# Gated linear attention in a fused kernel: the next block's feature chain moves into the output stage of the block in front

**Profile.** How to read it: one execution, slowest core, us unless ns; L and a number is a source line. 1 busy time by engine, 2 the same in 40 slices (tenths; PEclk the granted TensorE clock), 3 DMA queues, 4 the chain that set the end, 5 groups by cost and what they waited for, 6 DMA issues and landing times. The chain is left out here.

```text
span 1188.6 us, 10274 instructions
## 1 busy us (share of the span) xinstructions
PE 1067.3 (90%) x3644; PEld 620.6 (52%) x3644; DVE 475.2 (40%) x956; ACT 278.6 (23%) x555; POOL 229.3 (19%) x254
## 2 busy tenths in 40 slices
PE   4889897999979999999998999997987439898998
PEld 2435443544437766667744444444333238774775
DVE  4585756535321111111015442302678726763000
ACT  2213131450001111111111111114663412343000
POOL 1111111100630000000024556321364410000000
PEclk9898899999989999999999999999897659999999
DMA  9600000030467666667343012000033354332440
GB/s 357 261 0 1 1 1 0 1 151 1 163 239 207 209 204 210 209 215 216 93 161 114 25 46 71 1 1 9 0 139 145 142 205 146 102 103 76 125 158 18
DMA packets 52659, 134.38 MB, mean 113 GB/s; under 512 B 5328, under 2 KB 21712, under 8 KB 49792
## 3 DMA queue, kind: packets, MB, share of 16 engines
q1 hardware_dynamic: 42448, 106.12, 26.9%
q0 software_dynamic: 5664, 18.35, 4.5%
q10 hardware_dynamic: 4496, 9.26, 2.1%
HBM read 95.69 MB, written 38.28 MB: 113 GB/s over the span
## 5 line engine op out<-in xcount | busy, mean ns | idle before, releaser
L1031 PE MATMUL ps<-arena 128*128 128x256 f32 (+1 forms) x768 | 170.7, 383 | 8.0 <-DVE arena L1101 8.0
L1031 PEld LDWEIGHTS ps<-arena 128*128 128x128 f32 (+1 forms) x768 | 140.5, 183 | 41.9 <-issue 15.6
L2026 PE MATMUL ps<-arena,xnt 128*128 128x256 f32 x448 | 102.6, 386 | 4.1 <-DVE arena L2183 2.8
L1113 DVE TENSOR_TENSOR arena<-ps,arena 128x256 f32<-128x256 f32 (+1 forms) x48 | 20.3, 424 | 203.6 <-ACT arena L1072 203.6
L2026 PEld LDWEIGHTS ps<-arena,xnt 128*128 128x128 f32 x448 | 86.3, 194 | 20.3 <-issue 5.8
L1150 POOL DMA_INDIRECT arena<-expert_out,small x32 | 34.3, 1071 | 279.5 <-DMA expert_out<-arena 270.5
L1046 PE MATMUL ps<-arena 128*128 128x512 f32 (+1 forms) x192 | 85.1, 592 | 0.0
L718 PE MATMUL ps<-xnt,arena 128*128 128x512 f32 (+1 forms) x192 | 83.5, 592 | 0.0
L1624 PE MATMUL ps<-arena 128*128 128x512 f32 x128 | 67.7, 676 | 12.3 <-DVE rows L1668 9.8
L718 PEld LDWEIGHTS ps<-xnt,arena 128*128 128x128 f32 (+1 forms) x192 | 34.6, 181 | 46.7 <-issue 46.6
L418 PE MATMUL ps<-arena 128*128 128x512 f32 x128 | 57.3, 596 | 1.3 <-ACT arena L362 1.3
(11 more groups left out here) (303 smaller groups left out, 1454.7 us busy)
## 6 DMA issues: line engine op xcount, KB each, us to landing
xnt<-in_chunks_dram SPq DMA_DIRECT2D x48, 512.0 KB, 3.5
arena<-in_w_expert_dram SPq DMA_DIRECT2D x16, 1408.0 KB, 6.2
arena<-in_w_expert_dram SPq DMA_DIRECT2D x16, 768.0 KB, 5.3
rows_kept<-rows SPq DMA_DIRECT2D x4, 2050.0 KB, 6.9
expert_in<-arena SPq DMA_DIRECT2D x1, 8192.0 KB, 33.5
arena<-expert_in SPq DMA_DIRECT2D x64, 128.0 KB, 6.5
expert_out<-arena ACTq DMA_DIRECT2D x16, 512.0 KB, 6.6
rows<-in_x_dram SPq DMA_DIRECT2D x4, 1024.0 KB, 15.9
```

What stands on the lines that cost most here:

```text
L1031: mm = pe.matmul(ps[0:FROWS[m], up_bank[p][m], h * CAP:(h + 1) * CAP], w[:, j, lo:lo + FROWS[m]], k.xet[p][:, j, :], start=(j == 0), stop= ...
L2026: mm = pe.matmul(bank((what, i))[:, hh * SEL:(hh + 1) * SEL], chunk(what, i)[:, j, hh * P:(hh + 1) * P], ht[:, j, :], start=(j == 0), stop ...
```

**Old kernel.**

| what | value |
|---|---|
| median of 3 runs | 1193.08 us |
| lowest and highest | 1186.43 and 1194.52 us |
| the profiled execution | 1190.39 us, of it 1188.6 us span |
| mean granted clock of TensorE | 0.949 |

**Computes.**

```python
xn = layernorm(x)                        # eps 1e-5, no weights
q  = silu(xn @ Wq.T) * 32 ** -0.5        # 32 wide
k  = sigmoid(xn @ Wk.T)                  # 32 wide
gf = log_sigmoid(-k)                     # exp(gf) is the decay, per key column
for t in range(2048):                    # state S: 32 x 512
    S    = exp(gf[t])[:, None] * S + k[t][:, None] * xn[t][None, :]
    o[t] = q[t] @ S
go  = o @ Wog.T + xn @ Wig.T             # two 512 x 512 projections
rms = o * rsqrt(mean(o * o) + 1e-5) * g_weight
x   = x + rms * go * sigmoid(go)
# the next layer starts with layernorm(x): the "second normalise" below
```

**Patch.** VectorE's list for each n becomes: mask, copy, state steps, `row_stats(n + 2)`, `post(n, 0)`, `features(n + 1)`, `post(n, 1..3)`, `normalise_rows(n + 2)`. TensorE computes qk(n + 1) between `project_out(n, 0)` and `turn(n, 2)`, ScalarE takes its sigmoids between `sg_out(n, 0)` and `ot_out(n, 2)`, Pool runs `prefixes(n + 1)` ahead of the second normalise's `rsqrt`. The second normalise of blocks 0 to 2 goes from VectorE to ScalarE (`ln2`, an Identity activation with scale and bias; Pool computes the bias); that of block 3 stays on VectorE.

At the start, block 0's x comes in four loads of 256 KB, and its layernorm runs tile by tile (`first_rows`), as do its transposes. Only the first 144 columns of the constants are loaded on ScalarE's queue; the rest follows x on SP's. The zero fill's source is written before, not after, the first statistics.

```diff
@@ tasks (PSUM banks)
-    tasks = [("xT", 0, j) for j in range(KT)]
+    tasks = [("xT", 0, j) for j in range(KT)] + [("qk", 0)]
     for n in range(NB):
-        tasks += [("qk", n), ("AT", n), ("KST", n)]
+        tasks += [("AT", n), ("KST", n)]
...
-        tasks += [("U", n)] + [("o", n, i) for i in range(BT)] + [("oT", n, i) for i in range(BT)]
+        tasks += [("U", n)] + [("o", n, i) for i in range(BT)] + [("oT", n, 0), ("oT", n, 1)]
+        if n + 1 < NB:
+            tasks.append(("qk", n + 1))
+        tasks += [("oT", n, 2), ("oT", n, 3)]
@@ sync
+            for i in range(BT):
+                sp.dma_start(rows[:, i, 0:D], io["x"][i * P:(i + 1) * P, :]).then_inc(first_in[i], 16)
+            sp.dma_start(k.con[:, EARLY:], io["consts"][:, EARLY:]).then_inc(s["rest_in"], 16)
@@ gpsimd
-            for n in range(2):
-                pool.wait_ge(s["ln_stats"], n + 1)
-                if n:
-
-                    pool.wait_ge(s["ln_out"], n)
-                rsqrt(rstd, ve, mv[:, :, 1], 1.0, s["ln_rstd"])
+            for i in range(BT):
+                pool.wait_ge(s["first_stats"], i + 1)
+                rsqrt(rstd[:, i:i + 1], ve[:, i:i + 1], mv[:, i, 1:2], 1.0, s["first_rstd"])
...
+                if n + 1 < NB:
+                    prefixes(n + 1)
                 pool.wait_ge(s["ln2_stats"], n + 1)
+                if n:
+                    pool.wait_ge(s["ln2_out"], n)
                 rsqrt(rstd2, ve2, mv2[:, :, 1], 1.0, s["ln2_rstd"])
+                if n == NB - 1:
+                    break
+                pool.wait_ge(s["ln2_rstd"], n + 1)
+                pool_done(pool, pool.tensor_tensor(shift2, mv2[:, :, 0], rstd2, ALU.mult))
+                pool.tensor_scalar(shift2, shift2, -1.0, None, ALU.mult).then_inc(s["ln2_shift"], 1)
@@ scalar
-            act.dma_start(k.con[:, :], io["consts"]).then_inc(k.s_con, 16)
...
+            act.dma_start(k.con[:, 0:EARLY], io["consts"][:, 0:EARLY]).then_inc(k.s_con, 16)
...
+            def ln2(n):
+                act.wait_ge(s["ln2_shift"], n + 1)
+                for i in range(BT):
+                    t = n * BT + i
+                    ins = act.activation(rows[:, t, D:2 * D], rows[:, t, 0:D], ACT.Identity, bias=shift2[:, i:i + 1],
+                                         scale=rstd2[:, i:i + 1])
+                ins.then_inc(s["ln2_out"], 1)
+
+            xt_out(0)
+            sigmoids(0)
+            for n in range(NB):
                 if n + 1 < NB:
                     xt_out(n + 1)
+                if n:
+                    ln2(n - 1)
...
                 sg_out(n, 0)
+                if n + 1 < NB:
+                    sigmoids(n + 1)
                 ot_out(n, 2)
@@ tensor
+            for i in range(BT):
+                pe.wait_ge(s["first_out"], i + 1)
+                for j in range(KT):
+                    mm = pe.transpose(bank(("xT", 0, j))[:, i * P:(i + 1) * P], xn[0][:, i, j * P:(j + 1) * P], ident)
+                    if i == BT - 1:
+                        mm.then_inc(ring.filled, 1)
+            features(0)
...
                 project_out(n, 0)
+                if n + 1 < NB:
+                    features(n + 1)
                 turn(n, 2)
@@ vector
+            def first_rows():
+
+                for i in range(BT + 1):
+                    if i < BT:
+                        dve.wait_ge(first_in[i], 16)
+                        done(dve.bn_stats(stats[:, i, :], rows[:, i, 0:D]))
+                        dve.bn_aggr(mv[:, i, :], stats[:, i, :]).then_inc(s["first_stats"], 1)
+                    if i:
+                        dve.wait_ge(s["first_rstd"], i)
+                        dve.wait_ge(s["first_stats"], i)
+                        dve.tensor_scalar(xn[0][:, i - 1, :], rows[:, i - 1, 0:D], mv[:, i - 1, 0:1], rstd[:, i - 1:i],
+                                          ALU.subtract, ALU.mult).then_inc(s["first_out"], 1)
...
+                if n and i == 0:
+                    dve.wait_ge(s["ln2_shift"], n)
                 done(dve.bn_stats(stats2[:, i, :], x))
...
-            normalise_rows(0)
-            dve.wait_ge(k.s_con, 16)
+            first_rows()
+            dve.wait_ge(s["rest_in"], 16)
             row_stats(1)
+            features(0)
+            normalise_rows(1)
             for n in range(NB):
-                features(n)
-                if n + 1 < NB:
-                    normalise_rows(n + 1)
...
-                for i in range(BT):
+                post(n, 0)
+                if n + 1 < NB:
+                    features(n + 1)
+                for i in range(1, BT):
                     post(n, i)
...
+                if n + 2 < NB:
+                    normalise_rows(n + 2)
```

More of the change, by code:

```diff
@@ L40 @@
 _n = 0
-for _name, _w in (("ident", P), ("causal", P), ("before", P), ("ones", P), ("own", 16), ("cq", 16), ("ck", 16), ("pre", 16),
+for _name, _w in (("ident", P), ("neghalf", NT), ("causal", P), ("before", P), ("ones", P), ("own", 16), ("cq", 16), ("ck", 16), ("pre", 16),
                   ("expert", NE), ("rank", NE), ("restart", NT * NE), ("decay", NT),
-                  ("neghalf", NT), ("addmask", 3 * P), ("earlier", P), ("slot", SEL),
+                  ("addmask", 3 * P), ("earlier", P), ("slot", SEL),
                   ("number", 2 * NT)):
@@ L47 @@
 NCONST = _n
+EARLY = P + NT
 SMALL = 256
@@ L275, in gated_linear_attention @@
     x_in = [k.sem(f"x_in{n}") for n in range(NB)]
+    first_in = [k.sem(f"first_in{i}") for i in range(BT)]
     s = sems(k, "gla", """w_qk_in w_og_in w_ig_in gw_in ln_stats ln_rstd ln_out xnt_out decay_out qsig_out
              products prefixes k_scaled kd_out features qst_out att_out kst_out state_out o_out square_out rr_out ot_out go_full go_empty sg_out sg_used
-             og_out ln2_stats ln2_rstd ln2_out zero_out zeros_in""")
+             og_out ln2_stats ln2_rstd ln2_shift ln2_out first_stats first_rstd first_out rest_in zero_out zeros_in""")
     dve_done, act_done, pool_done = k.chain["dve"], k.chain["act"], k.chain["pool"]
@@ L287, in _ @@
         def _(sp):
+            for i in range(BT):
+                sp.dma_start(rows[:, i, 0:D], io["x"][i * P:(i + 1) * P, :]).then_inc(first_in[i], 16)
+            sp.dma_start(k.con[:, EARLY:], io["consts"][:, EARLY:]).then_inc(s["rest_in"], 16)
             for n in range(NB):
-                x = io["x"].rearrange("(t p) d -> p t d", p=P)[:, n * BT:(n + 1) * BT, :]
-                sp.dma_start(rows[:, n * BT:(n + 1) * BT, 0:D], x).then_inc(x_in[n], 16)
-                if n == 0:
+                if n:
+                    x = io["x"].rearrange("(t p) d -> p t d", p=P)[:, n * BT:(n + 1) * BT, :]
+                    sp.dma_start(rows[:, n * BT:(n + 1) * BT, 0:D], x).then_inc(x_in[n], 16)
+                else:
                     sp.dma_start(w_qk, io["w_qk"]).then_inc(s["w_qk_in"], 16)
@@ L315, in prefixes @@
                 pool.wait_ge(s["products"], n + 1)
+                if n == 0:
+                    pool.wait_ge(s["rest_in"], 16)
                 if n:
@@ L376, in xt_out, with sigmoids @@
                                    ACT.Copy).then_inc(ring.empty(("xT", n, j)), 1)
-            act.dma_start(k.con[:, :], io["consts"]).then_inc(k.s_con, 16)
-            xt_out(0)
-            for n in range(NB):
+            act.dma_start(k.con[:, 0:EARLY], io["consts"][:, 0:EARLY]).then_inc(k.s_con, 16)
+            def sigmoids(n):
                 ring.full(act, ("qk", n))
@@ L463, in turn_x, with features @@
                     mm.then_inc(ring.filled, 1)
-            turn_x(0)
-            for n in range(NB):
+            def features(n):
                 if n == 0:
@@ L522, in done @@
                 dve_done(dve, ins)
+            def first_rows():
[9 more added lines that the diff above has]
+                                          ALU.subtract, ALU.mult).then_inc(s["first_out"], 1)
+                dve.wait_ge(s["first_out"], BT)
+                dve.sem_inc(s["ln_out"], 1)
             def row_stats(n):
                 dve.wait_ge(x_in[n], 16)
-                if n:
-                    dve.wait_ge(s["ln_out"], n)
+                dve.wait_ge(s["ln_out"], n)
                 for i in range(BT):
@@ L536, in normalise_rows @@
             def normalise_rows(n):
-                dve.wait_ge(s["ln_rstd"], n + 1)
+                dve.wait_ge(s["ln_rstd"], n)
                 if n >= 2:
@@ L612, in post @@
                     ins.then_inc(s["ln2_stats"], 1)
-            row_stats(0)
             dve.memset(og, 0.0).then_inc(s["zero_out"], 1)
@@ L653, in _ @@
                     row_stats(n + 2)
-                for i in range(BT):
+                post(n, 0)
+                if n + 1 < NB:
+                    features(n + 1)
+                for i in range(1, BT):
                     post(n, i)
[L656 to L661, removed]
+                if n + 2 < NB:
+                    normalise_rows(n + 2)
+            dve.wait_ge(s["ln2_rstd"], NB)
+            for i in range(BT):
```

(4 more changed lines are left out.)

10 lines of the change are left out of this document (7 added, 3 removed).

**Effect.** The edit saved 1.6% of the run time.

The changed kernel takes 1169.86 us (median of 4 runs, 1169.42 to 1171.88) against 1191.07 (1186.43 to 1194.52) of the kernel before on the same chip: ratio 0.9844, 95% interval 0.9817 to 0.9871, or 18.6 us off (15.4 to 21.8); the two medians themselves lie 21.2 apart. The forecast was 1175, 15.2 off.

The account below looks back on a forecast made before the run. TensorE, 90% busy, was taken as the bound, its wait for the feature chain paid twice through a lowered clock. Gains 3.3 + 4.9 + 5.4 + 5.0 = 18.6, less 3.4 for clock, gave 1190.4 - 15.2 = 1175 us; range 1168 to 1186.

Parts of the forecast that it names:

- One block: Time between successive state updates with the new order, clock up: 4.9, 5.4 and 5.0 us less in the three periods.
- the new wait: TensorE ahead of the transposes of x, held by VectorE's normalise_rows(n+2) behind the late output steps: 2.6 us.
- Work taken off VectorE: Second normalise of blocks 0 to 2, 1.9 us each, becomes 3.2 on ScalarE, hidden ahead of its first output tile.
- The start: Tile-by-tile first norm and new loads: block 0's state update start (u0) at 40.4 to 40.6, 3.3 us earlier.
- four at nothing to 2.4, and take nothing: SP's queue: four further loads ahead of block 1's x delay it by 0 to 2.4 us, taken as 0.
- 3.6 at most: Upper bound on the start's gain: 3.58 us, as row_stats(1) waits for block 1's load until 18.50.
- The Trainium skill's fixed cost: Split loads at the start: 2.0 us per transfer would put u0 8 us later; doubted, chance 0.03.
- The clock: Lower granted clock behind the new waits: falls at two of three, 1.7 us each, 3.4 lost.
- the clock eats most of it: Rival: each new wait brings a full low stretch; only 3 to 8 us off, 1182 to 1187; chance 0.16.
- The start gives nothing: Rival: block 1's x lands 2.4 us or more later; 12 to 13 off, 1178; chance 0.1.
- The slower case: Rival: clock stays down until the first output projection ends, 16 us a block; 1220; chance 0.04.
- The sum: Start and three periods, 18.6 us with the clock up, less the clock's loss: 15.2 off.

Follow-up runs that it names:

- e4: Changed kernel with VectorE's normalise_rows(n+2) moved ahead of the features, between output step 0 and features(n+1); 1166.84 us, ratio 0.9832.
- e3: Changed kernel with the second normalise of blocks 0 to 2 back on VectorE, behind normalise_rows(n+2); 1180.64 us, ratio 0.9938.
- e6: Changed kernel with block 1's x loaded ahead of w_og and g_weight in SP's queue; 1168.32 us, ratio 0.9818.
- e10: Changed kernel with the rest of the constants back on ScalarE's queue, x still in four loads; 1170.52 us, one run.
- e11: Changed kernel with block 0's x in one load, the rest of the constants still behind it on SP's queue; 1173.98 us, one run.
- e5: e4 with mask and copy between VectorE's output steps, and causal product, keys and x's transposes between TensorE's input projections; 1160.87 us, ratio 0.9779.
- e1: Changed kernel with the old start: one load of x, all constants on ScalarE's queue, first layernorm for four tiles at once; 1172.53 us, ratio 0.9867.
- e7: Changed kernel with features(0) ahead of row_stats(1) on VectorE, and block 0's mask ahead of normalise_rows(1); 1171.84 us, ratio 0.9854.
- e8: Changed kernel with unread matmuls in TensorE's waits: nine in block 0, two in blocks 1 and 2, one in block 3; 1169.31 us, ratio 0.9845.
- e2: Kernel before, order unchanged, with unread matmuls filling TensorE's wait ahead of the causal product; 1178.82 us, ratio 0.9915.

**Why the prediction held, and where it missed.**

- **One block**: held. Periods 47.94, 47.64 and 44.58 for 47.7, 47.7 and 45.1; the decay's wait 1.50 for 1.5; the new wait 2.24 for 2.6, its place and releaser as named, and e4 shows that it sets the period of blocks 0 and 1.
- **Work taken off VectorE**: held. The four activations of ScalarE run from 90.77 and take 2.93 (forecast 3.2), no table load beside them, and ScalarE is idle for 2.94 ahead of its first output tile. ScalarE's timeline:

```profile
90.77 2.93 ACT L414 ACTIVATE rows<-rows,small 128x512 f32<-128x512 f32 x4
...
96.65 0.60 ACT L374 ACTIVATE arena<-ps 128x512 f32<-128x512 f32 x1 [2.94 <-PE ps L480]
```

  e3 prices the other side: 9.8 of the 16.4, since the normalise also delays the mask, and with the clock's falls in it.
- **The start**: the term of 3.3 was mis-sized in this profile, 1.7 measured. The tile-by-tile norm did its part: from the last tile's statistic (8.04) to its transposes (10.72) pass 2.7 for "some 3", of which the 0.7 of handshakes came from no row; features are at 11.97 on TensorE, and the decay was ready at 17.54, long before VectorE could use it. The step that failed is "four at nothing to 2.4, and take nothing": block 1's x was used 1.28 later in this profile, within the bounds, and passed on: features of block 0 at 22.99 for 21.8, causal product at 34.25 for 33.2, u0 at 42.10 for 40.4 to 40.6. Another 0.65 came behind the causal product, 7.85 for 7.2, where the clock rose only at 42.5. e6 shows that this x is the bound. Why it came later stays open (e10, e11). "3.6 at most" failed too, the other way: e3, e4 and e5 run the same steps up to u0, which stands at 41.70, 38.63 and 39.62, so 2.1, 5.2 and 4.2 earlier than 43.80. In all four the causal product follows the use of block 1's x by 14.5; from there to u0 pass 7.9 (after, e3), 5.8 (e4) and 6.1 (e5), depending on when the clock rose; the sum had it low throughout. Their mean gain is 3.3, so the term's size held on average, by an x that came later and a clock that rose earlier.
- **The Trainium skill's fixed cost**: "DMA: Bandwidth & Descriptors" (section "Anatomy of one DMA") puts 2.0 us on each transfer, fitted there for loads that GpSimd issues, where SP issues these; for four loads that is the estimate of 8. The profiles show -0.2 to 1.3 later for block 1's x, so the trace doesn't bear it out for loads queued behind one another. The first tile's statistic ran at 3.84, against 8.82 before and 6.58 with one load (e11), so 2.7 of that come with the split and 2.2 with the constants behind x.
- **The clock**: the term of 3.4 was mis-sized in this profile, 0.9 measured. I took two falls of three waits at 1.7; there was one, in block 3, and of half that price. Over the six kernels with these same three waits (after, e1, e6, e7, e10, e11) a fall came with the 2.24 us waits in 5 of 12 and within 2 us behind the 1.43 us wait in 5 of 6. From u0 to the attention's end e8, with no fall, takes 165.98; these six take 1.1 (after), 3.4 (e1), 5.0 (e6), 2.3 (e7), 1.6 (e10) and 4.1 (e11) more, 2.9 on average, with what is left at u0 of the start's low clock. A fall at a 2.24 us wait cost about 1.5 (e7) to 2.6 (e1, with the 0.9 that comes in the next period), a fall in block 3 0.9. So 3.4 is near the average, and this profile's 0.9 is a low draw.
- **The rivals**: "the clock eats most of it" needed 10 to 15 us lost; the dearest of the six, e6, lost 5.0. "The start gives nothing" needed an x later by 2.4 or more; no profile of the new start has it later than 1.3. The slower case needed a clock that stays down through the output stage; in e6 it rose at 91.5, 6.1 after work resumed at 85.35.
- **The sum** landed 1.2 from the attention's end by two misses of opposite sign, 1.6 too much at the start and 2.5 too little at the clock, with 0.3 in the periods. That is luck, as other profiles move either term by 2 us and more. The median lies 5 us under the forecast: these 1.2, the 2.1 behind the attention, and 2.0 by which the profiled run lies over the median. It is chance, too, that the 18.6 of the result equals the forecast's sum with the clock up: the clock did fall, and 2.1 lie outside the change.

What the change is made of: filling the old waits alone brings 12.15 (e2), the new order and start with the clock up another 9.0 (e8), and the changed kernel still loses 4.7 to low clock, most of it at its first causal product: 12.15 + 9.0 - 4.7 = 16.4. Each figure is a difference of two profiles, and u0 alone scatters by 3.5 over profiles of the same steps.

**What to carry to other kernels.**

Before you reorder to remove a wait of TensorE, read the granted clock behind it: here the slow work behind each wait of 5 us in blocks 1 and 2 cost another 3.2 to 3.5 (e2), and unread matmuls in the wait got that back without a reorder. When a chain is moved forward, list what then stands last on its engine, and see whether that fits into the idle time that the move opened (the normalise of e4 did). At the start of a kernel, order the loads by first use (e6: u0 3.4 earlier). Size a term that scatters from several profiles; for the start one gave 1.7, and four gave 3.3 on average.

**What the runs showed of the hardware.**

Equal waits do not always lower the clock: a fall came with 2.24 us in 5 of 12 cases, and behind 1.43 us in 5 of 6. So a single profile cannot size that term: in the six kernels the second period, of identical steps, runs from 47.28 to 50.02. Waits filled with unread matmuls kept the clock at 1.00 through the four blocks in e2 and e8.
